# Key rows strided by product, one accumulating pick per part, and extra mask products in layer 0's loop

## The chip, the cores and the metric

The kernel is one program on the 8 cores of one Trainium2 chip. Every core has five engines with a queue of instructions each: PE (TensorE, matrix products), DVE (VectorE), ACT (ScalarE), POOL (GpSimd) and SP (SyncE, which here issues every DMA). The metric is the device time, in microseconds (us), of the slowest of the eight cores in one execution. Engines run on their own and meet only through semaphores, and at a barrier at the end of each block of the program.

## The reference, cut to what matters

`x` is 16 batches of 56 tokens with 128 features, `ctx_1024` 16 batches of 1500 context rows. Four layers follow one another, each a gated cross attention of the tokens over the context and a gated feed forward part:

```python
x = x + jnp.tanh(g_xattn[0]) * _L0_xattn_ref(_layernorm(x), ctx_1024, ctx_1024, ...)
x = x + jnp.tanh(g_ffn[0])   * _L0_ffn_ref(_layernorm(x), ...)        # fake-quantised
x = x + jnp.tanh(g_xattn[1]) * _L1_xattn_ref(_layernorm(x), ctx_1024, ctx_1024, ..., mask)
x = x + jnp.tanh(g_ffn[1])   * _L1_ffn_ref(_layernorm(x), ...)        # mixture of experts
x = x + jnp.tanh(g_xattn[2]) * _L2_xattn_ref(_layernorm(x), ctx_1024, ctx_1024, mask, bias, ...)
x = x + jnp.tanh(g_ffn[2])   * _L2_ffn_ref(_layernorm(x), ...)        # slots, GRU
x = x + jnp.tanh(g_xattn[3]) * _L3_xattn_ref(_layernorm(x), ctx_1024, ctx_1024, ...)
x = x + jnp.tanh(g_ffn[3])   * _L3_ffn_ref(_layernorm(x), ...)        # experts
```

All attentions have 16 heads of 8 features. Layer 0's uses only the first 56 keys of every head's flattened slice, with a causal mask. Layers 1 to 3 attend over all 1500 keys, and each score is a product of 8 features that must keep float32 precision.

## The kernel before

Layer 0 is computed for all 16 batches on every core (the quantisation needs a maximum over all tokens); from layer 1 on a core has 2 batches. The program is a row of stages, each a block of code per engine with a barrier behind it: layer 0 attention, layer 0 feed forward, layer 1 attention, and so on. The order of work on each engine is written out by hand as loops with lags; there is no scheduler.

**Key rows.** In layers 1 to 3 queries and keys are each split into three bf16 parts (`PARTS = 3`), and six products of parts add up to a float32 score: `PRODUCTS = [(0, 0), (0, 1), (0, 2), (1, 0), (1, 1), (2, 0)]`, as (query part, key part). The scores of a pair of heads are then one matmul over 6 x 16 = 96 rows: row r of the 16 (two heads of 8 features) for product i. The keys stand in the tensor `k_rows` (`k.kx`) with product i at partitions 16i to 16i+15. `lay_keys` puts them there: for each of the 6 products and 2 halves h one DMA on SP's queue copies 64 partitions of a part (`parts_region` in layers 1 and 2, `k_parts` in layer 3) to 16 partitions x 4 head pairs x 1500 keys, so 12 DMAs for a batch's or key set's rows ("a lay"). Layer 1 adds 12 rows for positions, at partitions 96 to 107.

**Lays.** Layer 1's two lays are issued in layer 0's attention, behind the loads (`P.sync_lay(sp, 0)`, `P.sync_lay(sp, 1)`, which is also behind the wait for `turned`). Layer 2's are issued in layer 1's attention and feed forward, layer 3's first in layer 2's feed forward and its other three within layer 3's loop over 48 chunks of 125 keys (chunk 0 to 11 need the first, 12 to 23 the second, and so on).

**Queries.** The queries must stand in the same rows. `k.pick` (`pick_rows`) holds 0/1 tables, built on POOL at the start; PE multiplies the query parts by them ("the picks"). For each of 8 head pairs it writes three blocks of 32 partitions: one matmul where both products of the block use the same query part, two accumulating ones otherwise, in all 40 matmuls with 32 x 112 outputs. DVE and ACT then copy the result into `q_blocks`, scaled with `row_head`, which zeroes the rows of the other head. `keep_clock` runs matmuls of `k.pick` with itself whose result nobody reads.

**Layer 0's loop** runs over 16 batches with lags: iteration i does `scores(i)`, `turn(i - 2)` (transposes of the normed scores), a step of projecting layer 1's keys and values (`P.tensor`), `weigh(i - 3)` and, at every second i, `project`. `scores(b)` starts with `mask_repeats(b)` bf16 products identity x causal mask of 128 x 448 into the score bank, of which the last one counts; then 16 score matmuls of 8 rows by 64. Ahead of the loop PE waits for the last query rows to be copied out of PSUM (`emptied_up_to`), for `val_moved` and for `const_ready`, which counts the bf16 identity and mask. DVE subtracts the row maximum into the ring `sc` (`scores0`, 4 slots), ACT takes the exponential, DVE sums, POOL multiplies by the inverse (`norm`, L854) and PE transposes. Layer 0's feed forward weights (`W0.pack`) are loaded into the ring's memory and quantised, turned by PE (`turn_gate_up`, `turn_down`, semaphore `W0.turned`, 4 at the end) before the ring is used.

The lines that the prediction speaks of: L629 mask products, L634 scores, L646 turn, L655 weigh, L665 project, L1301 and L1296 the projections between them, L854 norm, L938 the last turn of `W0`; L1573 to L1576 and L2679 to L2682 picks, L1618 and L2718 `q_blocks`; L1381 and L2596 lays; L2552 and L2562 layer 3's key and value projections, L2768 its scores, L2833 ACT's `q_blocks`.

Of the kernel before, what the change touches and what calls it, by code (L numbers as in the profile page):

```python
# [30 lines left out]
HEADS, HD = 16, 8  # L31
# [53 lines left out]


# [28 lines left out]
def constants():  # L115
# [19 lines left out]
    c["row_head"] = (p[:, None] // HD) % 2 == np.arange(2)[None]  # L135
# [65 lines left out]
def program(nc, d, out):  # L201

    ctx = ExitStack()
    with ctx:
# [35 lines left out]
        k.pick = sb("pick_rows", [128, 3, HT, 2, 2 * HD], BF16)  # L240
# [59 lines left out]
def pick_rows(pool, k):  # L300

    pool.memset(k.pick[:], 0.0).then_inc(k.pick_done, 1)
    pool.wait_ge(k.c_in, 16)
    pool.wait_ge(k.pick_done, 1)
    for kind, block in ((0, 0), (0, 1), (1, 0), (2, 1)):
        pool.tensor_copy(k.pick[:, kind, :, block, :].rearrange("p (h f) r -> p h f r", h=2),
                      k.ident.rearrange("p (h r f) -> p h f r", h=2, f=HT // 2)).then_inc(k.pick_done, 1)


def keep_clock(pe, k, bank, n):  # L310

    table = k.pick[:].rearrange("p i t a r -> p (i t a r)")
# [151 lines left out]
def layer0_attention(k, scope, P, W0, P2):  # L464
# [21 lines left out]
    sc = k.sb("scores0", [128, RING, HT, S], scope=scope)  # L486
# [36 lines left out]
    W0.take(sc[:].rearrange("p r t s -> p (r t s)"),  # L523
# [8 lines left out]
    def mask_repeats(i):  # L532

        return {0: 4, 1: 3}.get(i, 1 if i < PREP_REST + PREP_STEPS else 2)

    with nc.Block() as block:
        @block.sync
        def _(sp):
# [6 lines left out]
            P.sync_loads(sp)  # L545
            P.sync_lay(sp, 0)
# [7 lines left out]
        def _(pe):  # L554
# [83 lines left out]

            def turn(b):

                pe.wait_ge(normed, b + 1)
                for a in range(2):
                    if b >= 1:
                        pe.wait_ge(p_moved, 2 * (b - 1) + a + 1)
                    for t in range(4):
                        ins = pe.transpose(ps[0:S, T_BANK + a, t * 128:(t + 1) * 128], sc[:, b % RING, 4 * a + t, :], k.ident)  # L646
# [21 lines left out]
            for n in (USERS - 2, USERS - 1):  # L668
                pe.wait_ge(*emptied_up_to(n))
            pe.wait_ge(val_moved, STRIP_B)  # L670
            pe.wait_ge(const_ready, 3)
            pe.wait_ge(rows_zero, 2)
            for i in range(B_ALL + PROJECT_LAG):
                if i < B_ALL:
                    scores(i)
                if 0 <= i - TURN_LAG < B_ALL:
# [5 lines left out]
                if i == B_ALL + WEIGH_LAG:  # L682
                    pe.wait_ge(k.pick_done, 5)
# [6 lines left out]
        def _(act):  # L690
# [34 lines left out]
            def exp(b):  # L725

                act.wait_ge(shifted, b + 1)
                act.activation(sc[:, b % RING], sc[:, b % RING], ACT.Exp).then_inc(exped, 1)  # L728
# [20 lines left out]
        def _(v):  # L749
# [43 lines left out]
            def shift(b):  # L793
# [7 lines left out]
                v.tensor_tensor(sc[:, b % RING], bank, top[:, b % 2, :].unsqueeze(2).to_broadcast([128, HT, S]),  # L801
                                ALU.subtract).then_inc(shifted, 1)

            def total(b):
# [4 lines left out]
                v.tensor_reduce(sums[:, b % 2, :], sc[:, b % RING], X, ALU.add).then_inc(summed, 1)  # L809
# [40 lines left out]
        def _(pool):  # L850
            def norm(b):

                pool.wait_ge(inv_done, b + 1)
                pool.tensor_tensor(sc[:, b % RING], sc[:, b % RING],  # L854
# [290 lines left out]
def attention_context(k, scope, layer):  # L1145
# [1929 lines left out]
```

## Time and profile before

| | us |
|---|---|
| median of 3 executions (558.61, 560.0, 575.55) | 560.0 |
| profiled execution | 559.56 |
| its span on the slowest core, core 2 | 557.6 |
| time around that span | 1.96 |
| spans of the cores 0 to 7 | 548.3, 555.2, 557.6, 544.8, 547.3, 555.5, 555.5, 547.2 |
| busy on core 2: PE, DVE, ACT, POOL | 428.3, 394.2, 280.0, 191.2 |

The stages on core 2, by the first instruction of each: layer 0's loop from 54.35, layer 1's picks at 161.65, layer 2's at 292.31, layer 3's at 412.65, layer 3's first scores at 418.21, the output at 555.58. A time in a row is counted from the span's start of its own core, so the same line can be compared between cores.

### The profile page before, as it was taken

Reading aid. Unit: us, or ns where it says so; the run is one execution under the profiler, and the core shown is the slowest. Engines: PE = TensorE matmul, PEld = TensorE weight load, DVE = VectorE, ACT = ScalarE, POOL = GpSimd, SP = SyncE. Lnnn points to the kernel's source line nnn. Section 1 sums busy time; section 2 is a strip of 40 time slices with the busy share of each in tenths; the row PEclk is TensorE's granted clock in tenths of the full one; section 3 lists DMA queues with packets and bytes.
Section 4 is the critical chain, followed back from the end, with each engine's and each line's share of the span. In section 5 each row is a group of like instructions: output and inputs, shape, how many; then the busy total and the mean of one; then the engine's idle time right before and its main releaser. Section 6 shows DMA issues by size and latency. Waiting matters only on the chain. (4 is left out here: it accounts for less than half of the span.)

```text
span 557.6 us, 10452 instructions; the slowest of 8 cores (544.8 to 557.6 us)
## 1 busy us (share of the span) xinstructions
PE 428.3 (77%) x3965; PEld 275.9 (49%) x3968; DVE 394.2 (71%) x906; ACT 280.0 (50%) x489; POOL 191.2 (34%) x211
## 2 busy tenths in 40 slices
PE   8899999998687888846537999925359678888824
PEld 3446866753234756636524877714245334454311
DVE  2575577887768878966768767534256978999954
ACT  3436145444328867742034978622427566546611
POOL 4228123620005405300310010000355899868810
PEclk9888678887788888987765999965757999999975
DMA  8603940296000293409993000038594997590000
GB/s 227 169 1 52 120 80 2 35 126 169 1 1 2 73 121 50 125 2 276 221 180 77 2 25 2 1 104 195 70 124 98 117 112 78 70 99 2 2 0 5
DMA packets 14398, 44.84 MB, mean 80 GB/s; under 512 B 2554, under 2 KB 2794, under 8 KB 14236
## 3 DMA queue, kind: packets, MB, share of 16 engines
q1 hardware_dynamic: 14348, 44.18, 45.1%
q8 instruction: 31, 0.51, 0.4%
q14 instruction: 19, 0.16, 0.1%
HBM read 25.10 MB, written 0.06 MB: 45 GB/s over the span
## 5 line engine op out<-in xcount | busy, mean ns | idle before, releaser
L2851 DVE TENSOR_REDUCE top<-ps 125x16 f32<-125x896 f32 x48 | 52.0, 1084 | 11.2 <-PE ps L2768 11.2
L2829 ACT ACTIVATE probs<-ps 125x896 f32<-125x896 f32 x48 | 43.9, 914 | 31.9 <-PE ps L2784 31.7
L2904 POOL TENSOR_TENSOR folded<-probs 125x448 f32<-125x448 f32 x48 | 54.4, 1132 | 7.3 <-ACT probs L2829 6.2
L2784 PE MATMUL ps<-own_head,minus_top_T 128*128 128x448 bf16 x96 | 26.6, 358 | 7.5 <-ACT minus_top_T L2821 7.5
L854 POOL TENSOR_TENSOR scores<-scores,inverse 128x448 f32<-128x448 f32 x16 | 15.7, 984 | 45.0 <-DVE inverse L811 44.9
L2768 PEld LDWEIGHTS ps<-q_blocks,k_rows 128*128 128x128 bf16 x384 | 24.0, 100 | 13.6 <-DMA k_rows<-k_parts 3.7
L1894 DVE CUSTOM_DVE_ANT_0 parts_region<-ps,l2a_fside,l2a_row_floor 112x1000 f32<-112x1000 f32 x16 | 20.1, 1259 | 14.3 <-PE ps L1700 14.1
L2768 PE MATMUL ps<-q_blocks,k_rows 128*128 128x112 bf16 x384 | 27.5, 216 | 3.2 <-DMA k_rows<-k_parts 3.0
L391 ACT ACT_TABLE_LOAD x16 | 20.5, 1283 | 18.3 <-PEq L1663 11.1
L1818 ACT ACTIVATE l1a_probs_T<-ps 125x448 f32<-125x448 f32 x48 | 23.4, 546 | 12.4 <-PE ps L1715 12.2
L728 ACT ACTIVATE scores<-scores 128x448 f32<-128x448 f32 x16 | 9.2, 577 | 40.3 <-DVE scores L801 40.3
L2863 DVE TENSOR_REDUCE sums<-folded 125x16 f32<-125x448 f32 x48 | 29.2, 607 | 0.3 <-POOL folded L2904 0.3
L2798 PE MATMUL ps<-probs,v_scaled 125*32 125x224 f32 x384 | 27.7, 362 | 1.2 <-POOL v_scaled L2914 1.2
L1803 ACT ACTIVATE parts_region<-parts_region,xn_T 112x1500 f32<-112x1500 f32 x16 | 24.8, 1550 | 5.5 <-DVE xn_T L1900 5.3
L1818 ACT ACTIVATE l2a_probs_T<-ps 125x448 f32<-125x448 f32 x48 | 23.0, 546 | 6.1 <-PE ps L1715 6.1
L1715 PEld LDWEIGHTS ps<-const_pack,parts_region 112*125 112x125 f32 x192 | 24.6, 197 | 2.4 <-issue 0.9
L1418 POOL TENSOR_SCALAR tok_tmp<-scratch 128x500 f32<-128x500 f32 x6 | 3.6, 605 | 64.5 <-ACT scratch L1312 63.1
L1715 PE MATMUL ps<-const_pack,parts_region 112*125 112x112 f32 x192 | 24.8, 281 | 0.0
L2587 POOL TENSOR_TENSOR k_rest<-k_T,k_parts 128x500 f32<-128x500 f32 x12 | 13.6, 1132 | 28.3 <-ACT k_parts L2580 28.3
L574 PE MATMUL ps<-l2a_fside 128*32 128x320 f32 x256 | 22.0, 487 | 1.6 <-DVE k_rows L759 1.4
L1698 PE MATMUL ps<-k_rows,l2a_q_blocks 96*112 96x500 bf16 x48 | 20.8, 433 | 2.9 <-DVE xn_T L1894 1.5
L646 PE MATMUL ps<-const_pack,scores 128*56 128x128 f32 x128 | 21.1, 321 | 1.6 <-POOL scores L854 1.6
(423 smaller groups left out, 1152.6 us busy)
## 6 DMA issues: line engine op xcount, KB each, us to landing
k_rows<-parts_region SPq DMA_DIRECT2D x48, 187.5 KB, 15.6
k_rows<-k_parts SPq DMA_DIRECT2D x48, 187.5 KB, 9.6
l2a_fside<-in_fside SPq DMA_DIRECT2D x5, 656.2 KB, 19.0
experts<-in_experts SPq DMA_DIRECT2D x8, 384.0 KB, 9.4
parts_region<-in_ctxT SPq DMA_DIRECT2D x4, 750.0 KB, 12.3
l2a_fside<-in_fside SPq DMA_DIRECT2D x1, 1968.8 KB, 10.8
k_rows<-in_pack_l1a SPq DMA_DIRECT2D x2, 752.0 KB, 17.1
ctx<-in_ctxT SPq DMA_DIRECT2D x2, 750.0 KB, 9.8
```

The lines of the kernel that those rows point to most:

```text
L574: ins = pe.matmul(ps[STRIP_ROWS * j:STRIP_ROWS * (j + 1), slot(n) + c, 0:cols], wt[:, at:at + STRIP_ROWS], src[:, j * cols:(j + 1) * cols] ...
L646: ins = pe.transpose(ps[0:S, T_BANK + a, t * 128:(t + 1) * 128], sc[:, b % RING, 4 * a + t, :], k.ident)
L1715: ins = pe.transpose(ps[0:CH, T_BANK + g, j * TP:(j + 1) * TP], lg_at(t)[:, c * CH:(c + 1) * CH], k.ident[0:TP, 0:TP])
L1803: act.activation(lg_at(t), lg_at(t), ACT.Exp, bias=neg[:, u, t:t + 1], accum_out=sums[:, u, t:t + 1]).then_inc(p_ready, 1)
L1818: act.activation(pT[:, t // 2 % 2, g * GT:(g + n) * GT, t % 2 * TP:(t % 2 + 1) * TP].rearrange("p (g j) n -> p g j n", g=n), ps[0:CH, T_BA ...
L2768: ins = pe.matmul(pair_of(m)[:, a, at * TP:(at + 1) * TP], C.kx[:, n % SETS3, t, c * CH:c * CH + 128], qx[:, b, t, :], start=(at == 0), st ...
L2784: ins = pe.matmul(heads(pair_of(m)[:, a, :]), minus_T[:, m % SLOTS_S].rearrange("p a n -> p (a n)"), own_head[:, a * HEADS // 2:(a + 1) * ...
L2798: ins = pe.matmul(ps[32 * g:32 * g + 32, O_BANK, 0:GQ], vs[:, m % RING, 32 * g:32 * g + 32], pr[:, m % RING, g * GQ:(g + 1) * GQ], start=( ...
L2829: act.activation(pr[:, m % RING, :].rearrange("p (a n) -> p a n", a=2), pair_of(m)[0:CH], ACT.Exp).then_inc(exped, 1)
L2851: v.tensor_reduce(top[:, m % FOLD_RING, :].rearrange("p (a h) -> p a h", a=2), pair_of(m)[0:CH].rearrange("p a (h q) -> p a h q", q=S), X, ...
L2863: v.tensor_reduce(sums[:, m % RING, :], folded[:, m % FOLD_RING, :].rearrange("p (h q) -> p h q", h=HEADS), X, ALU.add).then_inc(sum_done, 1)
L2904: pool.tensor_tensor(folded[:, m % FOLD_RING, :].rearrange("p (h q) -> p h q", h=HEADS), z[:, :, 0:S // 2], z[:, :, S // 2:S], ALU.add).th ...
```

## The change

There are five edits.

1. `lay_keys` writes product i to partitions i, i+6, i+12, ..., so row r of product i is at partition 6r+i (`product_rows`). The number, sizes and order of the DMAs stay. `row_head` follows.
2. The pick tables hold, for each part and head pair, all 96 columns at once (zero where the product uses another part). Three matmuls of 96 x 112 add up a head pair: 24 in place of 40, in all three layers. The tables are three times as large (2304 columns for 768), and are built with 6 copies for 4.
3. To make room, half of the ring `sc` is now in `xn_T` (slots 2 and 3), and `W0.pack` is loaded into batch 0's half of `k_rows`. So layer 1's first lay waits for `W0.turned` at 4.
4. PE's `repeat_mask(4)`, four mask products into a bank that nobody reads, ahead of the wait for the last query rows (the waits for `val_moved`, `const_ready` and `rows_zero` come before it now), and once more at iteration 2 ahead of the first `turn`.
5. `mask_repeats(2)` is 2, not 1.

```diff
-    c["row_head"] = (p[:, None] // HD) % 2 == np.arange(2)[None]
+    c["row_head"] = p[:, None] // (len(PRODUCTS) * HD) == np.arange(2)[None]
...
-        k.pick = sb("pick_rows", [128, 3, HT, 2, 2 * HD], BF16)
+        k.pick = sb("pick_rows", [128, PARTS, HT, 2 * HD, len(PRODUCTS)], BF16)
...
+def pick_queries(pe, k, q, tile):
+
+    for t in range(HT):
+        for part in range(PARTS):
+            ins = pe.matmul(tile(t), k.pick[:, part, t].rearrange("p r i -> p (r i)"), q[part],
+                            start=(part == 0), stop=(part == PARTS - 1))
+    return ins
+
+
+def product_rows(rows, i):
+
+    return rows[i:len(PRODUCTS) * 2 * HD:len(PRODUCTS)]
...
-    sc = k.sb("scores0", [128, RING, HT, S], scope=scope)
+    sc_rows = k.sb("scores0", [128, RING // 2, HT, S], scope=scope)
+    sc_late = k.xnT[:].rearrange("p (r t s) -> p r t s", t=HT, s=S)
+    sc = [sc_rows[:, n] for n in range(RING // 2)] + [sc_late[:, n] for n in range(RING // 2)]
...
-    W0.take(sc[:].rearrange("p r t s -> p (r t s)"),
+    W0.take(k.kx[:, 0].rearrange("p t n -> p (t n)").bitcast(F32),
...
-        return {0: 4, 1: 3}.get(i, 1 if i < PREP_REST + PREP_STEPS else 2)
+        return {0: 4, 1: 3, 2: 2}.get(i, 1 if i < PREP_REST + PREP_STEPS else 2)
...
             P.sync_loads(sp)
+            sp.wait_ge(W0.turned, 4)
             P.sync_lay(sp, 0)
...
+            def repeat_mask(n):
+
+                for _ in range(n):
+                    pe.matmul(ps[:, Y_BANK, 0:HT * S].rearrange("p (t s) -> p t s", s=S), ident16[:],
+                              causal16[:].unsqueeze(1).to_broadcast([128, HT, S]), start=True, stop=True)
...
-            for n in (USERS - 2, USERS - 1):
-                pe.wait_ge(*emptied_up_to(n))
             pe.wait_ge(val_moved, STRIP_B)
             pe.wait_ge(const_ready, 3)
             pe.wait_ge(rows_zero, 2)
+            repeat_mask(4)
+            for n in (USERS - 2, USERS - 1):
+                pe.wait_ge(*emptied_up_to(n))
             for i in range(B_ALL + PROJECT_LAG):
                 if i < B_ALL:
                     scores(i)
+                if i == TURN_LAG:
+                    repeat_mask(4)
                 if 0 <= i - TURN_LAG < B_ALL:
                     turn(i - TURN_LAG)
...
-            sp.dma_start(kx[ROWS * i:ROWS * (i + 1), u, h * HT // 2:(h + 1) * HT // 2, :],
+            sp.dma_start(product_rows(kx, i)[:, u, h * HT // 2:(h + 1) * HT // 2, :],
```

The head of layer 0's loop on PE, before:

```order
22 L574 MATMUL ps<-xn_T,l2a_fside 32x224 x32
23 L629 MATMUL ps<-l2a_fside 128x448 x4
24 L634 MATMUL ps<-kv_rows,q_rows 64x56 x16
25 L1301 MATMUL ps<-l2a_fside,parts_region 125x128 x4
26 L629 MATMUL ps<-l2a_fside 128x448 x3
27 L634 MATMUL ps<-kv_rows,q_rows 64x56 x16
28 L1301 MATMUL ps<-l2a_fside,parts_region 125x128 x4
29 L629 MATMUL ps<-l2a_fside 128x448
30 L634 MATMUL ps<-kv_rows,q_rows 64x56 x16
31 L646 MATMUL ps<-const_pack,scores 56x128 x8
32 L1301 MATMUL ps<-l2a_fside,parts_region 125x128 x4
```

And after, where L660 is `repeat_mask`, L647 the mask product (L629 before), L652 the scores and L670 the turn:

```order
22 L592 MATMUL ps<-xn_T,l2a_fside 32x224 x32
23 L660 MATMUL ps<-l2a_fside 128x448 x4
24 L647 MATMUL ps<-l2a_fside 128x448 x4
25 L652 MATMUL ps<-kv_rows,q_rows 64x56 x16
26 L1328 MATMUL ps<-l2a_fside,parts_region 125x128 x4
27 L647 MATMUL ps<-l2a_fside 128x448 x3
28 L652 MATMUL ps<-kv_rows,q_rows 64x56 x16
29 L1328 MATMUL ps<-l2a_fside,parts_region 125x128 x4
30 L647 MATMUL ps<-l2a_fside 128x448 x2
31 L652 MATMUL ps<-kv_rows,q_rows 64x56 x16
32 L660 MATMUL ps<-l2a_fside 128x448 x4
33 L670 MATMUL ps<-const_pack,scores 56x128 x8
```

Nine mask products are new: four ahead of the loop, one in `scores(2)` and four behind it; nothing else moved. On SP's queue layer 1's first lay, before (the rest of the queue is behind it: the lay's second half, kpos and the context of batch 1, and the second lay):

```order
13 L1381 DMA k_rows<-parts_region 16x4x1500 [waits l1a_rest1]
14 L1381 DMA k_rows<-parts_region 16x4x1500 x5
15 L1385 DMA k_rows<-parts_region 12x4x1500 [waits l1a_pos_ready]
16 L1381 DMA k_rows<-parts_region 16x4x1500 [waits l1a_rest1]
17 L1381 DMA k_rows<-parts_region 16x4x1500 x5
```

And after:

```order
13 L1408 DMA k_rows<-parts_region 16x4x1500 [waits l1a_rest1,l0w_turned]
14 L1408 DMA k_rows<-parts_region 16x4x1500 x5
15 L1412 DMA k_rows<-parts_region 12x4x1500 [waits l1a_pos_ready]
16 L1408 DMA k_rows<-parts_region 16x4x1500 [waits l1a_rest1]
17 L1408 DMA k_rows<-parts_region 16x4x1500 x5
```

One wait is new, and every DMA keeps its place and its shape.

## Rows read from the trace of the kernel before

**Rows 1.** Spans and granted clock of all cores.

```profile
core 2: 557.6 us, clock 0.825
...
core 6: 555.5 us, clock 0.831
```

**Rows 2.** Timeline of PE, core 2, head of layer 0's loop (start us, us).

```profile
54.35 1.08 PE L629 MATMUL ps<-l2a_fside 128*128 128x448 bf16 x4 [1.08 <-ACT q_rows L697]
...
63.00 1.91 PE L646 MATMUL ps<-const_pack,scores 128*56 128x128 f32 x8 [0.26 <-POOL scores L854]
...
71.66 0.56 PE L629 MATMUL ps<-l2a_fside 128*128 128x448 bf16 x1
```

**Rows 3.** The same of core 6, and a stop in its iteration 6.

```profile
53.84 1.08 PE L629 MATMUL ps<-l2a_fside 128*128 128x448 bf16 x4 [1.08 <-ACT q_rows L697]
...
62.49 1.24 PE L646 MATMUL ps<-const_pack,scores 128*56 128x128 f32 x8 [0.45 <-POOL scores L854]
...
67.99 0.40 PE L629 MATMUL ps<-l2a_fside 128*128 128x448 bf16 x1
...
77.28 0.67 PE L634 MATMUL ps<-kv_rows,q_rows 8*64 8x56 f32 x8 [1.16 <-issue]
```

**Rows 4.** First and last start: L665 of cores 6, 2 and 5, L629 of 5.

```profile
L665 PE MATMUL ps<-l2a_fside,att_T x16: 306/354/405, 80.7 to 128.2; 128*112 128x128 f32 x16
L665 PE MATMUL ps<-l2a_fside,att_T x16: 306/354/405, 82.0 to 129.5; 128*112 128x128 f32 x16
L665 PE MATMUL ps<-l2a_fside,att_T x16: 306/354/405, 84.7 to 132.1; 128*112 128x128 f32 x16
...
L629 PE MATMUL ps<-l2a_fside x24: 389/403/581, 54.7 to 120.5; 128*128 128x448 bf16 x24
```

**Rows 5.** Windows, core 2: busy of PE, PEld, DVE, ACT, POOL; granted clock, DMA share, GB/s.

```profile
70.00:72.00 2.00, 2.00 (x13) 0.52 (x11) 0.94 (x3) 1.54 (x3) 0.94 (x1) 0.50 1.05 107
...
428.00:430.00 2.00, 1.50 (x17) 0.98 (x15) 1.32 (x4) 1.87 (x4) 2.00 (x3) 1.00 1.05 351
398.00:408.00 10.00, 2.03 (x9) 1.44 (x7) 2.32 (x7) 2.58 (x4) 1.06 (x1) 0.50 1.06 115
```

**Rows 6.** Instructions on `pick_rows`, core 2: layer 1, layer 3 (first and last start).

```profile
L1576 PE MATMUL ps<-l2a_fside,pick_rows x16: 227/230/230, 161.7 to 162.5; 128*32 128x112 bf16 x16
...
L2682 PE MATMUL ps<-q_parts,pick_rows x16: 300/301/301, 412.7 to 414.0; 128*32 128x112 bf16 x16
```

**Rows 7.** Timeline of DVE, core 2: `q_blocks` of layers 1, 2 and 3.

```profile
162.82 1.27 DVE L1618 TENSOR_SCALAR l2a_fside<-ps,const_pack 96x448 bf16<-96x448 f32 x2
...
294.12 1.27 DVE L1618 TENSOR_SCALAR l2a_q_blocks<-ps,const_pack 96x448 bf16<-96x448 f32 x2 [0.43 <-PE ps L1576]
...
414.38 1.27 DVE L2718 TENSOR_SCALAR q_blocks<-ps,const_pack 96x448 bf16<-96x448 f32 x2 [1.19 <-PE ps L2682]
```

**Rows 8.** Timeline of PE, core 2: layer 3's scores of chunks 0 and 12.

```profile
418.21 0.93 PE L2768 MATMUL ps<-q_blocks,k_rows 128*128 128x112 bf16 x8 [1.87 <-DMA k_rows<-k_parts]
...
451.74 0.57 PE L2768 MATMUL ps<-q_blocks,k_rows 128*128 128x112 bf16 x8 [1.12 <-DMA k_rows<-k_parts]
```

**Rows 9.** Timelines, core 2: layer 3's lays on SP, ACT at its loop's start, PE after layer 2's feed forward.

```profile
395.69 7.61 SPq L2596 DMA_DIRECT2D k_rows<-k_parts  x12
...
417.84 1.15 ACT L2833 ACTIVATE q_blocks<-ps,const_pack 96x448 bf16<-96x448 f32 x2 [7.29 <-PEq L2665]
...
403.99 0.74 PE L443 MATMUL ps<-l2f_pack,att_T 128*112 128x128 f32 x2 [4.88 <-PEq L2233]
```

**Rows 10.** Timelines, core 2: PE's last turn of `W0`, POOL's tables, first mask, last rest.

```profile
49.02 0.44 PE L938 MATMUL ps<-tok_tmp 128*112 128x128 f32 x2
...
10.78 1.54 POOL L306 CAST pick_rows<-const_pack 128x128 bf16<-128x128 f32 x4 [5.82 <-DMA const_pack<-in_pack_c]
...
24.29 5.28 POOL L1375 TENSOR_SCALAR l2a_fside<-l2a_fside 112x1500 f32<-112x1500 int32 x1 [11.96 <-DMA l2a_fside<-in_mask]
...
48.38 1.14 POOL L1362 TENSOR_TENSOR parts_region<-keys_region,parts_region 128x500 bf16<-128x500 f32 x1 [0.45 <-ACT parts_region L1329]
```

More of the change, by code:

```diff
@@ L304, in pick_rows @@
     pool.wait_ge(k.pick_done, 1)
[L305 to L307 removed]
+    for part in range(PARTS):
+        own = [i for i, (q, _) in enumerate(PRODUCTS) if q == part]
+        for h in range(2):
+            tables = k.pick[:, part, h * HT // 2:(h + 1) * HT // 2, :, own[0]:own[-1] + 1]
+            pool.tensor_copy(tables, k.ident[:, h * 64:(h + 1) * 64].rearrange("p (r f) -> p f r", f=HT // 2).unsqueeze(
+                3).to_broadcast(tables.shape)).then_inc(k.pick_done, 1)
+def pick_queries(pe, k, q, tile):
+    for t in range(HT):
+        for part in range(PARTS):
+            ins = pe.matmul(tile(t), k.pick[:, part, t].rearrange("p r i -> p (r i)"), q[part],
[3 more added lines that the diff above has]
+    return rows[i:len(PRODUCTS) * 2 * HD:len(PRODUCTS)]
 def keep_clock(pe, k, bank, n):
[L312 removed]
+    table = k.pick[:].rearrange("p i t r j -> p (i t r j)")
     for _ in range(n):
@@ L1564, in queries_tensor @@
             keep_clock(pe, k, 7, 5)
-        tile = lambda t: ps[:, Q_BANK + t // (HT // 2), t % (HT // 2) * TOK:(t % (HT // 2) + 1) * TOK]
+        tile = lambda t: ps[0:QK_ROWS, Q_BANK + t // (HT // 2), t % (HT // 2) * TOK:(t % (HT // 2) + 1) * TOK]
         pe.wait_ge(q_rest, 2)
-        for t in range(HT):
-            both, first, second = (k.pick[:, kind, t].rearrange("p i r -> p (i r)") for kind in range(3))
-            for c in range(len(PRODUCTS) // 2):
-                p0, p1 = PRODUCTS[2 * c][0], PRODUCTS[2 * c + 1][0]
-                out = tile(t)[2 * ROWS * c:2 * ROWS * (c + 1)]
-                if p0 == p1:
-                    ins = pe.matmul(out, both, q[p0], start=True, stop=True)
-                else:
-                    pe.matmul(out, first, q[p0], start=True, stop=False)
-                    ins = pe.matmul(out, second, q[p1], start=False, stop=True)
-        ins.then_inc(q_picked, 1)
+        pick_queries(pe, k, q, tile).then_inc(q_picked, 1)
         if not biased:
@@ L2672, in _ @@
             pe.wait_ge(q_split, 1)
-            for t in range(HT):
-                both, first, second = (k.pick[:, kind, t].rearrange("p i r -> p (i r)") for kind in range(3))
-                for c in range(len(PRODUCTS) // 2):
-                    p0, p1 = PRODUCTS[2 * c][0], PRODUCTS[2 * c + 1][0]
-                    out = ps[4 * HD * c:4 * HD * (c + 1), Q_BANK + t // (HT // 2), t % (HT // 2) * TOK:(t % (HT // 2) + 1) * TOK]
-                    if p0 == p1:
-                        ins = pe.matmul(out, both, q[:, p0, :], start=True, stop=True)
-                    else:
-                        pe.matmul(out, first, q[:, p0, :], start=True, stop=False)
-                        ins = pe.matmul(out, second, q[:, p1, :], start=False, stop=True)
-            ins.then_inc(q_picked, 1)
+            tile = lambda t: ps[0:QROWS, Q_BANK + t // (HT // 2), t % (HT // 2) * TOK:(t % (HT // 2) + 1) * TOK]
+            pick_queries(pe, k, [q[:, i, :] for i in range(PARTS)], tile).then_inc(q_picked, 1)
             C.values(pe, 0, 2)
```

14 lines of the change are left out of this document (7 added, 7 removed).

## The prediction

> **What bounds the kernel now.** I read the spans of the cores first. Core 2 sets the time with 557.6 us, and core 6 follows at 555.5 [rows 1]; the profiled execution's 559.56 is 1.96 more than the span and 0.44 under the median of 560.0. So an edit counts only as far as it shortens core 2, and until core 6 is the slowest.
>
> Next comes PE's timeline at the head of layer 0's loop, in two cores that run the same code. PE is the bound there: it waits 1.08 us ahead of the loop and 0.26 us ahead of the first turn, and then works without a gap. From the loop's first mask product to that of iteration 4 core 2 takes 71.66 - 54.35 = 17.31 us [rows 2] and core 6 67.99 - 53.84 = 14.15 [rows 3]. The instructions are the same; core 2's turn takes 1.91 us where core 6's takes 1.24, since core 2's granted clock is 0.50 there, the lower level of 1.2 GHz [rows 5], after a stretch of scores, projections and the two waits at the upper one. The fall costs 17.31 - 14.15 = 3.16 us. Over the whole loop, to L665's last start, core 2 takes 129.5 - 54.35 = 75.1 us and core 5 132.1 - 54.7 = 77.4 [rows 2, 4]. Core 6 takes 128.2 - 53.84 = 74.4: it has no early fall, but stops for 1.16 us in iteration 6 with nothing waited for [rows 3, 4]. A loop without either would take 75.1 - 3.16 = 72.0, so that stop and what follows it cost core 6 about 2.4.
>
> Then the waits of the key rows. Layer 3's first scores wait for `k_rows` until 418.21, and those of chunk 12 wait 1.12 us for the second lay [rows 8]. During a lay the DMA engines are fully busy (share 1.06) and move 115 GB/s; the same engines move 351 GB/s in 428 to 430, at the same share [rows 5]. A lay of 12 x 187.5 KB takes 20 us at 115 GB/s.
>
> **The change part by part.**
>
> *Mask products.* Four take 1.08 us, or 1.01 to the next instruction [rows 2]. The four ahead of the loop run in the wait of 1.08 that is there anyway: 0. The cover is ACT's and DVE's last copies of query rows; without it they would cost 1.0. The one more in `scores(2)` and the four ahead of the first turn are 0.25 + 1.01 = 1.26 us, of which the wait for `norm` hides 0.45 (core 6, upper clock [rows 3]); 0.8 is left on PE's path, since nothing is idle behind it for PE to catch up in. If they hold the clock, core 2's head takes 14.15 + 0.8 = 14.95 in place of 17.31: -2.4. If they don't, it is +0.8 in every core. No row of before shows the clock with these products; I take that they hold it, because core 6 shows the same stretch holding with nothing added, so that little is missing, and because PE's longest gap is the one that is filled.
>
> *Picks.* Layer 3's forty run in 15 steps of 0.093 us (starts from 412.7 to 414.0, three column blocks beside one another) at the lower clock, layer 1's in 15 steps of 0.057 [rows 6]. A matmul with 112 columns that uses all the array takes a step of its own: layer 3's first eight scores take 0.93 us with their last one's latency of about 0.3, 0.09 a step [rows 8]. So 24 steps take the place of 15: 9 x 0.093 = +0.85 us in layers 2 and 3 each, where DVE's `q_blocks` waits for the last pick (0.43 and 1.19 us idle [rows 7]), and 9 x 0.057 = 0.5 in layer 1. There DVE starts `q_blocks` without a wait, at 162.82 [rows 7], and the last pick, started at 162.5 and 0.23 long, ends just before [rows 6], so all but some 0.05 shows: +0.45. Fewer instructions don't help; the count of steps does the work. Bounds: 0 if a step is hidden by work that I don't see, 24 x 0.1 in each layer if the steps do not overlap with loads of weights. I take the middle, 2.15 in all.
>
> *Lays.* Number, size and issue of the DMAs stay; SP needs 7.61 us for 12 of them, and at the end of layer 2's feed forward PE waits 4.88 us for the barrier behind that [rows 9]. I take 0 change for the issue, as its descriptors are as many as before; 0.1 us more or less for each would be 1.2 on the path. For the landing the rows bound the rate between 115 GB/s and 351 GB/s, and a loss is not excluded (a rival, below). I take about 230, half way up, since 16 rows over 16 partitions in a row become 16 rows over 96. A value near either end gives the same time: lay one of layer 3 only has to land before the engines enter the loop, at 417.8, as ACT's start shows [rows 9], and the second before 451.74 - 1.12 = 450.62. At layer 3's start the wait on rows is then gone and the entry into the loop comes last, which the picks move by 0.85: first scores at 418.65 instead of 418.21, +0.45 in place of +0.85. At chunk 12 the 1.12 us go: -1.1, the next late thing being the scores of the chunk before, which leave PE no gap in other chunks that I could price.
>
> The Trainium skill ("SBUF — State Buffer", section "Door 1: The DMA port swizzle") states that a transfer's rate depends on how many of 16 ports its partitions reach: 104 GB/s at 1 MiB for partitions 0 to 15, 196 for 0 to 63. The trace agrees with the first as far as a transfer to 16 partitions goes, 115. By it the stride reaches more ports and the 64 source partitions become the limit, and a lay would take about 12 us as an estimate from that page; the sum would stay as it is.
>
> *The new wait.* `W0.turned` reaches 4 when L938 ends, 49.46. The lay waits for the last rest, which ends at 49.52 [rows 10]. 0.06 us to spare: 0 now, and if PE were later there, the whole of SP's queue behind it (both lays, kpos, the context of batch 1) would move by as much, with no one waiting for it before layer 1.
>
> *POOL's tables.* 512 columns take 1.54 us, so 768 take 2.3, and a fill three times as large about 1.5 more; behind them POOL waits 11.96 us for a mask [rows 10]: 0. The ring's move to `xn_T` changes no instruction's shape: 0.
>
> **Sum for core 2:** -2.4 + 0.45 + 0.85 + 0.45 - 1.1 = -1.75, a span of 555.85. Core 6 has no early fall, so it pays 0.8 there: 555.5 + 0.8 + 1.75 - 1.1 = 556.95, or 2.4 less if its stop goes with the shorter lays. The slowest core then lies at 555.9 to 557.0, 1.2 under before in the middle. That is 558.8 for the median; I take 558.6, since core 6's stop can only go one way.
>
> **The rivals.**
>
> *The clock falls anyway.* For it: both stretches around the products are weak work (scores of 8 rows by 64), and core 2's fall comes in them. Against it: core 6. All cores pay 0.8 and the picks: core 2 +0.8 + 1.75 - 1.1 = +1.45, so 561.5, slower than before. It decides as soon as the clock is at 0.50 anywhere in iterations 2 and 3. Core 6's turn runs at the upper level [rows 3], but its wait ahead of it was no shorter than core 2's, so the margin can't be read.
>
> *The lays stay at 115 GB/s.* Then the bound is not where rows are written. Chunk 12 keeps its 1.1, layer 3's start pays all 0.85, core 6 keeps its stop: core 6 at 555.5 + 0.8 + 2.15 = 558.45, so 0.85 over before's span: 560.9.
>
> *The lays get slower.* With 12 transfers that all touch the same 96 partitions they could get in one another's way. The lay of 396 has 22 us until the loop's start at 417.8 and takes 20 for its bytes; from 10% more it delays layer 3's scores one for one, and the second lay again. At half the rate that is 18 + 16 us: about 593. Against it speaks that the 351 GB/s of [rows 5] went to all partitions at once, over loads and a lay together.
>
> *More than I count.* If core 6 loses its stop (2.4), core 5 its longer fall (77.4 to about 72.8) and layer 2's feed forward starts its loads on cores that are less apart, 2 to 3 us more are in it: 556.
>
> **How the numbers follow.** Forecast 0.55 (558.6), clock falls anyway 0.24 (561.5), lays unchanged 0.07 (560.9), lays slower 0.03 (593), more gained 0.11 (556). These cases, the slow lay aside, run from 556 to 561.5; the picks' bounds (-2.1, +2), the issue's 1.2 and the differences between executions (1.4 us between the two lower of the three) widen it to 553.5 to 564. 2% is 11.2 us, about what a measurement of this kernel can tell from no change. Faster by more needs 11 us where all gains named here come to 2.4 + 2.4 + 1.1: 0.02. Slower by more is the slow lay and little else: 0.04. Within: 0.94.
>
> **What the profile after would show.** The clock at the upper level from the loop's start to iteration 4 in cores 2 and 5, turns of 1.24 us there, and that head in 14.95 us; no wait of PE on `k_rows` in layer 3; lays at some 200 GB/s; the picks over 24 steps, 1.4 us in layer 1 and 2.3 in layers 2 and 3, with `q_blocks` that much later; SP's first lay no later than the last rest. Wrong would make it: a stretch at 0.50 in the head; another core as the slowest by a fall elsewhere; an issue time of lays that is not 0.63 us each.

## The result, and the profile after

The changed kernel takes 554.13 us in the median of 8 executions (552.25 to 555.06) where the kernel before took 559.28 beside it. The ratio is 0.9924, with a 95% interval of 0.990 to 0.9947: 4.2 us less, between 3.0 and 5.6. The ratio leaves out executions in a second state, in which a die runs at another clock (575.55 us is one), and the medians count all, so they differ by 5.15 us. I had forecast 558.6 from 560.0, 1.4 us less. The time lies in my range and less than 2% under before, as I had said, but the gain is three times what I forecast.

The profiled execution took 553.3 us. Spans and granted clock of two cores; core 7 is now the slowest, 6.1 us under core 2 before [rows 1]:

```profile
core 2: 550.0 us, clock 0.839
...
core 7: 551.5 us, clock 0.834
```

Where the time went, from the first start of each stage's first line in each core (us, mean over the eight cores; the last two columns are the slowest cores):

| stage | before | after | before, core 2 | after, core 7 |
|---|---|---|---|---|
| start to first mask product | 53.8 | 53.6 | 54.35 | 54.36 |
| layer 0's loop | 75.05 | 72.37 | 75.13 | 72.37 |
| layer 0's feed forward, to the picks | 32.03 | 33.30 | 32.17 | 33.29 |
| layer 1, pick to pick | 129.3 | 129.0 | 130.7 | 129.5 |
| layer 2, pick to pick | 117.8 | 118.2 | 120.4 | 120.1 |
| layer 3, picks to the end | 143.5 | 141.9 | 145.0 | 142.0 |
| span | 551.4 | 548.3 | 557.6 | 551.5 |

Two stages give, layer 0's loop (2.7) and layer 3 (1.6), one takes back 1.3, and the rest is scatter between cores. PE's timeline at the loop's head, core 7, answers to [rows 2, 3]:

```profile
53.17 1.09 PE L660 MATMUL ps<-l2a_fside 128*128 128x448 bf16 x4
54.36 1.08 PE L647 MATMUL ps<-l2a_fside 128*128 128x448 bf16 x4
...
62.71 1.09 PE L660 MATMUL ps<-l2a_fside 128*128 128x448 bf16 x4
63.63 1.23 PE L670 MATMUL ps<-const_pack,scores 128*56 128x128 f32 x8
...
69.12 0.40 PE L647 MATMUL ps<-l2a_fside 128*128 128x448 bf16 x1
...
76.22 1.29 PE L652 MATMUL ps<-kv_rows,q_rows 8*64 8x56 f32 x32
```

The four products of L660 fill the wait of 1.08 us: the loop starts where it did. The turn takes 1.23 us, iteration 4 comes after 69.12 - 54.36 = 14.76, in all eight cores. And the scores of iteration 6, at 76.22, run as one row of 32: the stop of [rows 3] is gone as well. The whole loop takes 72.4 us in every core, where before it took 72.9 to 77.4.

Windows of core 7 (as [rows 5]; behind the busy times stand the granted clock, the DMA share and GB/s) show the lays in layer 0 and layer 3, and the first 10 us of layer 3's loop:

```profile
52.00:60.00 8.00, 7.90 (x108) 5.04 (x101) 3.27 (x6) 3.01 (x4) 2.82 (x1) 0.81 0.90 181
...
398.00:404.00 6.00, 0.74 (x2) 0.45 (x2) 1.12 (x4) 1.69 (x3) 0.00 (x0) 0.50 0.94 208
...
414.00:424.00 10.00, 7.86 (x60) 4.61 (x61) 7.76 (x10) 8.01 (x15) 5.45 (x6) 1.00 0.23 73
```

181 and 208 GB/s where before had 115 to 120, and a clock of 1.00 from 414 on. SP's queue, core 7: the issue takes as long as before [rows 9], so the rate is what changed. The first lay is issued at 49.58, 0.09 us behind the end of the last rest.

```profile
49.58 4.60 SPq L1408 DMA_DIRECT2D k_rows<-parts_region  x6
...
392.80 7.55 SPq L2613 DMA_DIRECT2D k_rows<-k_parts  x12
```

PE's timeline of core 7 in the feed forward and layer 3 (as [rows 6, 8]), and after it DVE's with the three `q_blocks` (as [rows 7]):

```profile
154.56 2.29 PE L329 MATMUL ps<-pick_rows 128*128 128x512 bf16 x5 [1.13 <-PEq L276]
...
409.56 2.47 PE L315 MATMUL ps<-q_parts,pick_rows 128*96 128x112 bf16 x24 [0.77 <-DVE q_parts L2722]
411.83 2.03 PE L2579 MATMUL ps<-l3a_pack,k_T 128*125 128x128 f32 x8
415.16 0.55 PE L2776 MATMUL ps<-q_blocks,k_rows 128*128 128x112 bf16 x8 [1.31 <-PEq L2682]
...
445.08 0.56 PE L2776 MATMUL ps<-q_blocks,k_rows 128*128 128x112 bf16 x8
```

```profile
161.65 1.27 DVE L1635 TENSOR_SCALAR l2a_fside<-ps,const_pack 96x448 bf16<-96x448 f32 x2 [0.48 <-PE ps L315]
...
292.10 1.27 DVE L1635 TENSOR_SCALAR l2a_q_blocks<-ps,const_pack 96x448 bf16<-96x448 f32 x2 [1.21 <-PE ps L315]
...
412.07 1.27 DVE L2726 TENSOR_SCALAR q_blocks<-ps,const_pack 96x448 bf16<-96x448 f32 x2 [1.97 <-PE ps L315]
```

PE's first line is the end of the feed forward's block: the wait for the barrier takes 1.13 us there (more on it below). DVE waits for the picks 0.48 us longer in layer 1 and 0.78 longer in layers 2 and 3. Yet from picks to first scores layer 3 takes 5.60 us, where before took 5.56: the wait for `k_rows`, 1.87 long, has become one of 1.31 for the barrier. The first scores take 0.55 and not 0.93 us, and chunk 12's, at 445.08, wait for nothing. From the first scores to chunk 12 are 29.92 us; before it was 451.74 - 418.21 = 33.53. I had put 1.1 on that stretch. Core 2 is the worst core here: over the eight cores the stretch takes 32.2 us before and 30.1 after. In the kernel before, the clock's fall of layer 2's end goes on for 5.5 to 5.8 us behind the first scores in cores 1, 2, 5 and 7, and cores 0, 4 and 6 have a second, short fall that starts 1.2 us behind them; core 3 has neither and takes 30.1 us without its wait at chunk 12, where core 2 takes 32.4 without its own. So the fall is worth about 2.3 us of core 2's 3.6, and the wait 1.1.

So two things needed an explanation: why every core has the same loop in layer 0, and what takes away the fall at layer 3's start, some 2.5 us beyond my 1.1.

### The profile page after: what moved, and what is told of

Read it like the earlier page. It is cut to its first block and busy times, and to the rows that moved or that the text cites. A ratio compares the mean times of both kernels' runs of the same rounds, so it can differ in the third digit from the quotient of the medians.

```text
span 551.5 us, 10380 instructions; the slowest of 8 cores (542.0 to 551.5 us)
## 1 busy us (share of the span) xinstructions
PE 428.0 (78%) x3929; PEld 277.7 (50%) x3929; DVE 396.7 (72%) x906; ACT 279.7 (51%) x489; POOL 192.1 (35%) x213
## 3 DMA queue, kind: packets, MB, share of 16 engines
q1 hardware_dynamic: 14348, 44.18, 32.2%
## 5 line engine op out<-in xcount | busy, mean ns | idle before, releaser
L406 ACT ACT_TABLE_LOAD x16 | 20.5, 1283 | 18.6 <-PEq L1680 11.6
L329 PE MATMUL ps<-pick_rows 128*128 128x512 bf16 x57 | 19.2, 478 | 3.8 <-PEq L276 2.0
L2922 POOL TENSOR_TENSOR v_scaled<-v,rinv 125x128 f32<-125x128 f32 x48 | 19.4, 406 | 5.2 <-DVE rinv L2877 2.8
L652 PEld LDWEIGHTS ps<-kv_rows,q_rows 8*64 8x64 f32 x512 | 18.3, 150 | 5.6 <-issue 5.6
## 6 DMA issues: line engine op xcount, KB each, us to landing
k_rows<-parts_region SPq DMA_DIRECT2D x48, 187.5 KB, 10.7
k_rows<-in_pack_l1a SPq DMA_DIRECT2D x2, 752.0 KB, 17.5
```

## The experiments

Ratios are to the kernel before on the same chip; stages are means over the eight cores of one profiled execution.

**e1. The changed kernel again.**

> The changed kernel as it is, on the chip of the next three, so that they can be compared. All theories: 0.992 of the kernel before (0.990 to 0.995), the head of layer 0's loop in 14.8 us at the upper clock in all eight cores. What it settles beyond that is whether layer 0's loop takes 72.3 us in every core again, as in the first profile, or whether that was one execution.

554.28 us, ratio 0.9932 (0.990 to 0.9963). The loop takes 72.36 to 72.38 us in all cores, head 14.75. Layer 3 takes 141.6. The feed forward takes 32.55 and not 33.3, so that part of the first profile was partly chance. Over 9 executions the slowest core's span is 553.2 in the mean and the mean core's 548.6; 23 of the kernel before have 556.9 and 550.3. So the mean core gains 1.7 us and the slowest 3.7: more than half of the gain is that the worst of eight cores is less far from the others.

**e2. Mask products alone**, on the kernel before (edits 4 and 5).

```diff
-        return {0: 4, 1: 3}.get(i, 1 if i < PREP_REST + PREP_STEPS else 2)
+        return {0: 4, 1: 3, 2: 2}.get(i, 1 if i < PREP_REST + PREP_STEPS else 2)
...
+            repeat_mask(4)
             for n in (USERS - 2, USERS - 1):
                 pe.wait_ge(*emptied_up_to(n))
...
+                if i == TURN_LAG:
+                    repeat_mask(4)
```

> The kernel before with edits 4 and 5 alone: nine more mask products, key rows and picks untouched. Theory A (the products hold the clock at the loop's head, the strided rows give the rest at layer 3): head of 14.95 us in all cores, no fall there, layer 0's loop 72 to 73 us where before took 75.1 in the mean; layer 3 as before, 143.5 us from its picks to the end; picks 0.45 and 0.85 us shorter than the changed kernel's; in all 2.5 to 3 us under before, a ratio of 0.995. Theory B (the falls and stops at the head come from the lays at 115 GB/s, which hold back the fetching of instructions, and the shorter lays remove them): the products add 0.8 us, falls or stops stay in some cores, ratio 1.001.

558.51 us, ratio 0.9996 (0.9964 to 1.0028): nothing that can be told from no change. Neither theory is right as a whole: A has the head, and B, which spoke of instructions held back, turns out (e4, e7) to have the right mechanism in the wrong place. The head is 14.75 us in all eight cores, as A said, but iterations 4 to 8 take 17.3 to 19.6 us where the changed kernel takes 14.93, again in all eight, and the loop 76.3. PE's timeline, core 1:

```profile
76.31 0.75 PE L634 MATMUL ps<-kv_rows,q_rows 8*64 8x56 f32 x15
78.23 0.81 PE L634 MATMUL ps<-kv_rows,q_rows 8*64 8x56 f32 x17 [1.17 <-issue]
78.97 1.37 PE L652 MATMUL ps<-const_pack,scores 128*56 128x128 f32 x8
...
82.34 1.96 PE L634 MATMUL ps<-kv_rows,q_rows 8*64 8x56 f32 x32
```

PE stops for 1.17 us in the middle of iteration 6's scores and then goes on at the lower level: scores 1.96 us for 1.29. It is core 6's stop of [rows 3], and now every core has it. In the kernel before, cores that had the fall in the head, core 2 for one, had no stop (iterations 4 to 8 in 15.1), and the two cores without a fall, 0 and 6, had it (0.90 and 1.16 us; 17.3 and 17.5). Core 3 had a short fall (head 15.3) and no stop. Each core paid one or the other.

**e3. No mask products**, strided rows and 24 picks kept.

```diff
-            repeat_mask(4)
...
-                if i == TURN_LAG:
-                    repeat_mask(4)
...
-        return {0: 4, 1: 3, 2: 2}.get(i, 1 if i < PREP_REST + PREP_STEPS else 2)
+        return {0: 4, 1: 3}.get(i, 1 if i < PREP_REST + PREP_STEPS else 2)
```

> The changed kernel without edits 4 and 5: strided rows and 24 picks stay, the nine mask products are gone and the waits ahead of the loop stand in the old order. Theory A: the clock falls at the head in several cores, head 17 us there and 14.1 in the others, layer 0's loop back at some 75 us in the mean; 2.5 us over the changed kernel, ratio 0.9965 to before. Theory B: head of 14.1 us everywhere, loop 71.5, 0.8 us under the changed kernel, ratio 0.990.

557.71 us, ratio 0.9972 (0.9945 to 0.9999), near A's 0.9965. PE's timeline, core 2:

```profile
53.39 1.08 PE L647 MATMUL ps<-l2a_fside 128*128 128x448 bf16 x4 [1.07 <-ACT q_rows L715]
54.40 1.29 PE L652 MATMUL ps<-kv_rows,q_rows 8*64 8x56 f32 x32
...
57.14 1.33 PE L647 MATMUL ps<-l2a_fside 128*128 128x448 bf16 x3
58.40 1.96 PE L652 MATMUL ps<-kv_rows,q_rows 8*64 8x56 f32 x32
...
64.55 1.91 PE L664 MATMUL ps<-const_pack,scores 128*56 128x128 f32 x8
...
73.20 0.42 PE L647 MATMUL ps<-l2a_fside 128*128 128x448 bf16 x1
```

The clock falls 3 us behind the wait of 1.07, and the head takes 73.20 - 53.39 = 19.81. Cores 3, 4 and 6 are alike (heads 18.6 to 19.9), and core 4 stays at the lower level until 90 us, so that its loop takes 83.5; core 5 has a short fall, core 7 none (14.15). Cores 0 and 1 ran layer 0 at a granted clock of 1.00 (see the last section). No core stops in iteration 6. So products and stride each remove one of two defects, and e2 and e3 with half the change give 0.2 and 1.6 us (from the ratios) where the whole gives 3.8 on the same chip (e1). The intervals are 1.5 to 1.8 us to either side, so it is the stages, core by core, that carry this, more than the totals.

**e4. Contiguous rows**, with the 24 picks and the mask products.

```diff
-    return rows[i:len(PRODUCTS) * 2 * HD:len(PRODUCTS)]
+    return rows[2 * HD * i:2 * HD * (i + 1)]
...
-        k.pick = sb("pick_rows", [128, PARTS, HT, 2 * HD, len(PRODUCTS)], BF16)
+        k.pick = sb("pick_rows", [128, PARTS, HT, len(PRODUCTS), 2 * HD], BF16)
```

> The changed kernel with product i back at partitions 16i to 16i+15; the 24 picks of 96 columns (in the old order of columns) and the mask products stay. If the stride is what makes the lays fast: 115 GB/s again, packets of 3000 B at 420 to 460 ns, a wait on the key rows of about 1.1 us at chunk 12 and up to 1.9 at layer 3's start, stops with nothing waited for in iterations 6 of layer 0's loop in some cores; 1.5 to 2.5 us over the changed kernel, ratio 0.996. If the lays are hidden anyway and layer 3's gain has another cause (the cores lie closer together): the same as the changed kernel, 0.992. If the lays are faster for another reason than the stride (the tensors' places in memory moved too): 200 GB/s here as well.

559.41 us, ratio 1.0001 (0.9972 to 1.0031): taking the stride out costs 5.1 us of median (3.9 by the ratios), twice what I expected. The lays are back at 119 GB/s (core 0), the loop at 75.7 us, and all eight cores stop in iteration 6, for 1.01 to 1.17 us.

```profile
54.00:68.00 14.00, 14.00 (x186) 10.78 (x188) 8.11 (x15) 3.03 (x7) 2.20 (x3) 0.81 1.06 119
```

The profile lists the packets that bring the engines' own instructions apart from the data, those here on queue q8 (in a line: packets, MB, share of the DMA engines' time). Packets by queue, core 0, first from 62.5 to 75 us, then from 75 to 77:

```profile
q1 hardware_dynamic: 563, 1.67, 103.2%
...
q1 hardware_dynamic: 48, 0.22, 27.9%
q8 instruction: 1, 0.02, 3.2%
```

None starts between 62.5 and 75 us, while the lay and behind it the context of batch 1 (750 KB) fill the DMA engines; the one before it started at 61.32, amid the lay, and took 1.76 us. The next starts as soon as they are free, at 75.04, and takes 1.02 us. PE's stop is from 76.5 to 77.5, so PE goes on 1.4 us after the packet's end.

Two counts over the traces tie stop and packet together. The stop stands ahead of PE's 855th matmul of the program in all 18 cores that have one (cores 0 and 6 of the kernel before, all of e2 and e4), although nine more mask products have moved that matmul from the 25th to the 16th of iteration 6's 32 scores: it is a place in the code and not in the loop. And in all 18, PE goes on 2.3 to 2.6 us after the packet's start, 1.2 to 1.6 after its end; what fills that last time is not shown. Where no core stops, the packet is earlier than that: 3.3 to 3.7 us ahead of this matmul in e7 below. A core of the kernel before whose clock fell in the head comes to it 1 to 6 us later, 2.6 us or more after the packet's start, and finds its code there; that is why each core had one defect or the other.

In the changed kernel the packet of the same place starts at 68.59 (e1, core 4), before PE needs it:

```profile
q1 hardware_dynamic: 54, 0.23, 27.7%
q8 instruction: 1, 0.02, 2.9%
```

(its window is 68 to 70). The Trainium skill ("Runtime: NRT & Kernel Launch", section "Instruction fetch mechanics") says that an engine fetches its code in blocks of 16 KiB over a DMA queue of its own while it executes the block before, mostly hidden. The packets of 16384 B agree; mostly hidden holds for the changed kernel, but not for e4's 1.0 to 1.2 us.

**e7. The context load put off.** That was still a reading of times and places; this run tests it. It is e2 with one wait on SP, the lay as slow as ever:

```diff
+            if P.ctx_after:
+                sp.wait_ge(*P.ctx_after)
             load_ctx(sp, n + 1)
...
             P.sync_loads(sp)
+            P.ctx_after = (normed, 4)
```

> The kernel before with the mask products (run e2) and one wait more on SyncE: the context of batch 1 (768 KB) is loaded only when layer 0's loop has normed its fourth scores, at about 73 us, and not straight behind the first lay. Rows stay contiguous, the lay stays at 115 GB/s. Theory A (PE stops in iteration 6 since its packet of instructions waits in the DMA engines behind the lay and the context load): without the context load ahead of it the packet comes at 72 us and not at 75, in time for the end of the code at 76.4; no stop in iteration 6, no fall there, iterations 4 to 8 in 14.95 us in place of 17.3 to 20, layer 0's loop in 72.4; 3 us under e2 in the mean core, ratio 0.994. Theory B (the stop has another cause, in the scores or in the loop's other engines): stop and fall stay, ratio 1.000. A cost of its own would show as a wait of batch 1's first projection on the context, from about 81 us.

556.59 us, ratio 0.9957 (0.9931 to 0.9983); e2 had 0.9996. Core 0, packets from 71.5 to 73.5, and PE's timeline:

```profile
q8 instruction: 1, 0.02, 5.3%
q1 hardware_dynamic: 12, 0.00, 1.1%
```

```profile
74.91 1.29 PE L635 MATMUL ps<-kv_rows,q_rows 8*64 8x56 f32 x32
76.12 1.24 PE L653 MATMUL ps<-const_pack,scores 128*56 128x128 f32 x8
```

The packet comes at 71.74 (it starts there and ends at 73.4), no core stops, iterations 4 to 8 take 14.93 and the loop 72.37 us in all eight cores, to the hundredth what the stride gives. Nothing of the rows was touched. Theory A stands: what the short lays do in layer 0 is to let PE's code through. Layer 3 takes 145.0 us here, so its part is the stride's and the picks' own. The runs e1, e2 and e4, with one profile each, split that part: from e2 to e4, which has the 24 picks (and edit 3) but slow lays, layer 3 goes from 143.9 to 143.1 us and its first scores to chunk 12 from 32.1 to 30.9; from e4 to e1, which differ in the stride alone, from 143.1 to 141.6 and from 30.9 to 29.9.

**e5 and e6. Which products hold the clock?** e5 has the four ahead of the loop alone, e6 the five at iteration 2. First e5's edit, then e6's:

```diff
-                if i == TURN_LAG:
-                    repeat_mask(4)
...
-        return {0: 4, 1: 3, 2: 2}.get(i, 1 if i < PREP_REST + PREP_STEPS else 2)
+        return {0: 4, 1: 3}.get(i, 1 if i < PREP_REST + PREP_STEPS else 2)
```

```diff
-            repeat_mask(4)
             for n in (USERS - 2, USERS - 1):
```

> The changed kernel with only the four mask products ahead of the loop; the five at iteration 2 are left out. The runs before this one show the nine to hold the clock in the head in every core (head 14.75 us), and that without them it falls between 55 and 63 us in most. Theory A (the fall is set off by the wait ahead of the loop): no fall in the head, head of 13.95 to 14.15 us in all cores, loop 71.6, 0.8 us under the changed kernel, ratio 0.992. Theory B (it takes the stretch up to the first turn as well): falls from 62 or 63 us in some cores, heads of 17.3 us there, ratio 0.996. In both the lays are short and iterations 4 to 8 take 14.95 us.

> The changed kernel with only the five mask products at iteration 2; the four ahead of the loop are left out, the waits there keep their new order. Theory A (the wait ahead of the loop sets it off): falls from 55 to 57 us as in the kernel without any, heads of 18 to 20 us in several cores, ratio 0.997. Theory B (the stretch before the first turn): no fall, head of 14.75 us in all cores, the same as the changed kernel, ratio 0.993; the four ahead are then for nothing, as they cost nothing.

e5: 553.48 us, 0.9922 (0.9891 to 0.9953); e6: 554.01, 0.9922 (0.989 to 0.9955). In e5 six cores fall from 62 or so, shortly (head 15.2 to 15.5, core 5 17.3), two not at all (14.14); in e6 four fall at 55 to 57, three for 3 us (head 16.0) and core 1 long (19.8). PE's timeline, core 5 of e5, then core 1 of e6:

```profile
60.48 1.71 PE L652 MATMUL ps<-kv_rows,q_rows 8*64 8x56 f32 x32
62.23 1.91 PE L670 MATMUL ps<-const_pack,scores 128*56 128x128 f32 x8
```

```profile
53.61 1.08 PE L647 MATMUL ps<-l2a_fside 128*128 128x448 bf16 x4 [1.12 <-DVE q_rows L785]
54.62 1.61 PE L652 MATMUL ps<-kv_rows,q_rows 8*64 8x56 f32 x32
```

So there are two weak places, and each group guards its own. The head's mean is 15.3 and 15.9 us for 14.75 with both and 16.7 before. Neither expectation is met whole: e5 has B's falls but, most of them being short, A's time, and e6 has A's falls in half of the cores only. In the time of the slowest core that half microsecond can't be seen: both runs are as fast as the changed kernel.

**e9. Layer 3's start.** In the kernel before, the lower level of the clock reached 4 to 6 us past layer 3's first scores in 7 of 8 cores (in three of them as the second fall named above). It did so in 7 of 8 of e2 and of e7 too, but in 2 of 8 of e4 and in 1 of 16 of the changed kernel's first two profiles (the expectation below has none; core 3 of the first was missed). e4 has the slow lays, so the picks were suspect. e9 is e7 with 0.86 us of idle products in that place:

```diff
             C.values(pe, 0, 2)
+            keep_clock(pe, k, 7, 2)
```

> Run e7 (contiguous rows, 40 picks, mask products, late context) with two products of keep_clock in layer 3 behind its second group of values, 0.86 us of PE's work in the wait ahead of the first scores. In layer 3 the clock's fall of layer 2's end reached 4 to 6 us past the first scores in 7 of 8 cores of the kernel before, 7 of 8 of e2 and 7 of 8 of e7, in 2 of 8 of e4 (contiguous rows, 24 picks) and in none of 16 of the changed kernel. Theory A (it is PE's work between the picks and the scores that decides, and the 24 picks, 0.85 us longer, are that work): with the two products the fall ends ahead of the first scores in most cores; first scores to chunk 12 in 30 to 31 us in place of 33.1; layer 3 from its picks in 142.7 in place of 145.0; about 2 us under e7, ratio 0.992. Theory B (it is the wait on the key rows, or the DMA's traffic, that decides): the fall and the 33 us stay, ratio 0.996.

554.46 us, ratio 0.9923 (0.9896 to 0.9951). No core's fall reaches the scores. PE's timeline, core 4 of e7 and then of e9, first scores and those of chunk 12:

```profile
413.25 0.93 PE L2781 MATMUL ps<-q_blocks,k_rows 128*128 128x112 bf16 x8 [1.78 <-DMA k_rows<-k_parts]
...
446.82 0.57 PE L2781 MATMUL ps<-q_blocks,k_rows 128*128 128x112 bf16 x8 [1.16 <-DMA k_rows<-k_parts]
```

```profile
413.75 0.57 PE L2782 MATMUL ps<-q_blocks,k_rows 128*128 128x112 bf16 x8 [1.18 <-DMA k_rows<-k_parts]
...
445.51 0.57 PE L2782 MATMUL ps<-q_blocks,k_rows 128*128 128x112 bf16 x8 [1.67 <-DMA k_rows<-k_parts]
```

First scores to chunk 12 take 31.5 us in the mean against 33.1 in e7: A's mechanism, with 1.6 us. The wait on the second lay grows, since PE is earlier, and in 5 of 8 cores a new fall stands behind it; layer 3 as a whole takes 144.2 and not 142.7 (e7: 145.0). The rest, from 31.5 to the changed kernel's 29.9 and without that second fall, goes with the wait at chunk 12 (1.4 us in the mean here), which the fast lays remove. And e9, with the rows and the 40 picks of the kernel before, takes 554.46 us where the changed kernel beside it (e10) takes 553.7, with intervals that overlap: eleven idle products put in waits and one load put off give nearly all that the change gives.

**e8, e10 and e11. Could the feed forward be held as well?** e8 adds six products of `keep_clock` in layer 0's feed forward; e10 is the changed kernel and e11 e8 once more, beside each other.

```diff
                              k.ident[0:rows, 0:rows]).then_inc(s["max_turned"], 1)
+                keep_clock(pe, k, (7, 4)[i], 1)
...
-            keep_clock(pe, k, 7, 8)
+            keep_clock(pe, k, 7, 10)
...
-            keep_clock(pe, k, 4, 6)
+            keep_clock(pe, k, 4, 7)
...
-            keep_clock(pe, k, 4, 5)
+            keep_clock(pe, k, 4, 6)
```

> The changed kernel with six more products of keep_clock in layer 0's feed forward, put where PE waited 0.3 to 0.8 us for DVE: one in each of the two spreads, two ahead of the first projection, one each ahead of and behind the second spread. In the changed kernel's two profiles the clock fell between 131 and 158 us in 11 of 16 cores, and this stretch took 33.0 us in the mean, 32.2 in the cores without a fall. Theory A (more work in the waits holds the clock here as it does in the loop's head): 32.2 us in all cores, 0.8 us less, ratio 0.9915. Theory B (the falls come from the waits that stay, 1.2 to 1.4 us each for the hidden layer and 1.13 at the block's end): falls in as many cores, 33 us, ratio 0.993.

> The changed kernel once more, on the same chip as e9 and e11. All theories: 0.993 of before (0.990 to 0.996), layer 0's loop 72.4 us in all cores and layer 3 in 141.9.

> The kernel of e8 once more, beside the changed kernel on one chip. In e8's profile layer 0's feed forward had a fall in 3 of 8 cores (11 of 16 in the changed kernel) and took 32.5 us where the changed kernel took 33.3 and 32.55. If that is worth anything to the slowest core, it stands 0.3 to 0.8 us under e10; if the slowest core is set by later stages, the two are the same.

e8: 553.04 us, 0.991 (0.9878 to 0.9942). Falls between 131 and 158 us are in 3 of 8 cores, at 146 or so alone (counted again, the changed kernel's first two profiles have them in 10 of 16), and the stage takes 32.5 us. e11 has 553.21 and e10 553.7, ratios 0.9902 and 0.9902 (0.9869 to 0.9935 and 0.9876 to 0.9928). Their profiles have such falls in 3 and in 4 of 8 cores, so that the six products thin them out is not confirmed. In e10's profile two cores run layer 0 at a granted clock of 1.00, and its loop takes 72.4 us in the other six only. The difference in time is less than can be told: e8 is not shown to beat the changed kernel, nor to be slower.

## Why the prediction was right in class and short in size

- **The bound and the head.** Right. PE sets the head, the fall costs about 3 us, and the products hold the clock: 14.76 us for 14.95, in all cores. Of my two reasons the second was too weak: with PE's longest gap alone filled (e5), the clock still falls at 61 to 63 us in six of eight cores. The four ahead cost nothing; the five at iteration 2 cost 14.76 - 14.15 = 0.6 and not 0.8.
- **"A value near either end gives the same time"**, on the lay's rate. This is the step that failed. I asked who waits for the rows and found only layer 3. In layer 0 nobody waits for the rows, but PE's next instructions wait in the same DMA engines. Core 6's stop stood in the rows; I priced its end at 2.4, put it among the rivals with 0.11, and took it for one core's accident. e2 shows that every core has it once the head is repaired. The term "mask products -2.4" was thus worth 0.2 us alone, and "lays 0 in layer 0" was worth the loop's 76.3 - 72.4 = 3.9.
- **Layer 1's and 2's picks.** +0.45 and +0.85 forecast, 0.48 and 0.78 measured at DVE.
- **Layer 3's picks.** Forecast +0.45, with the wrong sign. The 24 steps take longer, 0.78 at DVE for the 0.85 worked out, but lie in the wait for the rows, and they keep PE at work there: the clock is back before the scores. e9 shows 1.6 us for as much idle work in that place.
- **Chunk 12.** The wait of 1.1 went, as forecast. What the sum left out is the fall of the clock at the first scores: together the stretch gave 3.6 us from core 2 to core 7, and 2.1 in the mean core, for 1.1 in the sum.
- **Issue, new wait, tables.** 0, as forecast: SP's 7.55 for 7.61 us, the first lay issued at 49.58, straight behind the last rest.
- **Not seen.** Layer 0's feed forward takes 0.5 to 1.3 us more. Part of it is falls from 146 us on (7 of 8 cores in the first profile, 3 in e1's), where the kernel before has falls at 135 to 138 us alone, which cost it 0.3; why they came is open. The rest, 0.36 us, stands also in cores without any fall (32.2 us in e1, 31.8 in the kernel before): PE's wait for the barrier at the block's end is 1.1 us long and was 0.78. What ends that wait later is open as well. Six more products of `keep_clock` (e8) do not move the slowest core.
- **The rivals.** "The clock falls anyway" is out: 14.75 us in all eight cores in six kernels (12.6 in the two cores of e10 that ran at 1.00). "The lays stay at 115 GB/s" was run as e4 and lands level with before (forecast 0.9 over), with core 6's stop in all eight cores. "More than I count" was the nearest, with 556 for 554.1, and its first clause, that core 6 loses its stop, named the main gain, though as one core's and without its cause; it should have been in the sum.

The estimate from the Trainium skill's page "SBUF — State Buffer" ("Door 1: The DMA port swizzle"), 12 us for a lay, agrees: at 208 GB/s the 2.25 MB of layer 3's take 11. Median time to landing of its DMAs fell from 9.6 to 4.0 us, and of layer 1's and 2's from 15.6 to 10.7, as the page of the kernel before and that of the changed kernel list it:

```profile
k_rows<-parts_region SPq DMA_DIRECT2D x48, 187.5 KB, 15.6
k_rows<-k_parts SPq DMA_DIRECT2D x48, 187.5 KB, 9.6
...
k_rows<-parts_region SPq DMA_DIRECT2D x48, 187.5 KB, 10.7
k_rows<-k_parts SPq DMA_DIRECT2D x48, 187.5 KB, 4.0
```

## What to carry to other kernels

A long transfer has one more reader than its semaphore shows: the engines' own code. Where PE stops with nothing waited for, look for the last packet of instructions and for what fills the DMA engines ahead of it; here one wait on the issuing queue (e7) did for layer 0's loop what the faster layout did. A stop that comes at the same instruction in differently ordered kernels points to the code and not to the data. And where cores differ in which of two defects they show, price the repair of one with the other in place: here the halves of the change were worth 0.2 and 1.6 us, and both together 3.8.

## What the runs showed of the hardware that I had not expected

- Transfers from 64 partitions to 16 in a row ran at 115 to 120 GB/s, to every sixth of 96 at 181 to 208, with the same descriptors, sizes and issue time.
- In some executions two neighbouring cores have a granted clock of 1.00 in layer 0, where all others have 0.81. In e10's profile the loop of two such cores takes 64.8 us, for 72.4 in the others. e3's profile is another, where they end 5 to 28 us before the rest:

```profile
core 0: 535.7 us, clock 0.893
core 1: 527.9 us, clock 0.898
core 2: 556.0 us, clock 0.832
core 3: 549.0 us, clock 0.836
```

  The slowest core gains nothing by it (its time was 557.82). The Trainium skill ("TensorE: Matmul & The Clock Gate", section "Part 1: The HAM clock gate") has a limiter that takes a whole die to 13/16 of the clock once three of its cores run dense matmuls: 0.81 agrees, but here two cores of a die are held and two are not.
